# Spreading six routing parts of VectorE over eight expert tiles

## What was changed

The six routing parts of the second half (steps 15 to 20) sat behind tiles 7, 8, 9, 10, 11 and 12. They now sit behind tiles 7, 8, 10, 11, 13 and 14, and tiles 9 and 12 carry none. The steps that follow move along: TensorE's transposes of the coefficients (step 22) from tile 13 to 15, ACT's copy of them (step 21) from 15 to 17, and DVE's step 13 from tile 17 to 18.

```diff
-        MOE_PE = {4: 12, 5: 13, 13: 22}
-        MOE_ACT = {3: 5, 5: 10, 6: 12, 7: 14, 15: 21}
-        MOE_DVE = {1: (4,), 2: (5,), 3: (6, 7, 8), 4: (10,), 7: (15,), 8: (16,), 9: (17,), 10: (18,), 11: (19,), 12: (20,), 17: (13,)}
+        MOE_PE = {4: 12, 5: 13, 15: 22}
+        MOE_ACT = {3: 5, 5: 10, 6: 12, 7: 14, 17: 21}
+        MOE_DVE = {1: (4,), 2: (5,), 3: (6, 7, 8), 4: (10,), 7: (15,), 8: (16,), 10: (17,), 11: (18,), 13: (19,), 14: (20,), 18: (13,)}
```

## What the kernel has to compute

```python
scores = jax.nn.sigmoid(x @ gate_weight.T)            # 32 experts
sc = scores + gate_bias
# the 2 best of 4 groups of experts, then the 6 best experts in them
...
tw = tw / (tw.sum(-1, keepdims=True) + 1e-20) * ROUTED_SCALE
g = jnp.einsum('th,ehi->tei', x, w_gate)
u = jnp.einsum('th,ehi->tei', x, w_up)
eo = jnp.einsum('tei,eih->teh', jax.nn.silu(g) * u, w_down)
cw = (jax.nn.one_hot(topidx, E, dtype=x.dtype) * tw[..., None]).sum(1)
routed = jnp.einsum('te,teh->th', cw, eo)
...
out = routed + shared + ANCHOR_ALPHA * anchor         # 16 anchors, one per token
```

## The kernel as it stood

| What | Value |
|---|---|
| Time, median of 3 runs | 515.41 us (515.35 to 516.38) |
| Profiled execution | 513.01 us, span 511.1 us |
| Busy over the span: PE, DVE, ACT, POOL | 93%, 76%, 71%, 42% |
| 430 to 452 us of the trace (22.00 us): PE, DVE busy | 15.84, 20.91 us |
| 478 to 511.1 us (33.10 us): PE, DVE busy | 28.75, 20.37 us |
| First gate matmuls of two tiles in a row | start at 459.47 and 461.43 us |
| Granted TensorE clock from 409 us to the end | 1.00 |

### Its profile

The page is one execution under the profiler, slowest core; times in us unless marked ns, Lnnn a source line. Parts: engine busy times, 40 slices in busy tenths (PEclk is TensorE's granted clock), DMA queues, the critical chain, the costliest instruction groups (busy, mean ns, idle before and its releaser), DMA issues.

```text
span 511.1 us, 11132 instructions
## 1 busy us (share of the span) xinstructions
PE 474.2 (93%) x4372; PEld 305.2 (60%) x4372; DVE 390.6 (76%) x866; ACT 363.1 (71%) x662; POOL 213.2 (42%) x205
## 2 busy tenths in 40 slices
PE   7799899999989999999999999899899998779896
PEld 3335466666667765566666556576577665346564
DVE  4796999988665779875897997768855577986764
ACT  4645699999867765578998557778799866346453
POOL 5985978998510155400103551011000045256454
PEclk9999999999999999999999999999999999999999
DMA  8953213223265000003000000000089000019900
GB/s 274 176 100 68 63 29 44 43 42 63 42 126 103 1 1 1 1 2 107 1 1 1 2 1 2 1 1 2 12 194 217 4 2 1 1 41 206 199 1 21
DMA packets 48308, 28.09 MB, mean 55 GB/s; under 512 B 35740, under 2 KB 41344, under 8 KB 48128
## 3 DMA queue, kind: packets, MB, share of 16 engines
q1 hardware_dynamic: 46048, 23.50, 22.7%
q10 hardware_dynamic: 2208, 3.88, 2.2%
HBM read 19.90 MB, written 0.79 MB: 40 GB/s over the span
## 4 chain that ended last, share of the span: by engine, by line
PE 62%; DVE 23%; ACT 6%; issue 3%; DMA 3%; POOL 1%; SPq 0%; POOLq 0%; ACTq 0%; DVEq 0%
PE acc L1401 7%; PE acc L1402 6%; PE acc L1403 6%; PE bk L1332 6%; PE sco L1367 6%; PE sco L1368 6%; PE sco L1369 6%; DVE p_lo L900 5%; DVE mx L904 3%; DVE mx L858 2%; ACT p_hi L683 2%; ACT p_f L684 2%; DMA cols<-in_L_xattn_bk_dram 2%; PE sco L1289 1%; PE bk L1564 1%
## 5 line engine op out<-in xcount | busy, mean ns | idle before, releaser
L900 DVE TENSOR_TENSOR p_lo<-p_f,p_hi 128x512 f16<-128x512 f32 x141 | 102.7, 742 | 42.0 <-ACT p_f L684 41.6
L904 DVE TENSOR_REDUCE mx<-bk 128x1 f32<-128x512 f32 (+1 forms) x156 | 97.0, 661 | 14.0 <-PE bk L1332 13.7
L459 POOL TENSOR_TENSOR p_lo<-p_f,p_hi 128x512 f16<-128x512 f32 x63 | 75.1, 1196 | 52.6 <-ACT p_f L684 52.6
L495 POOL TENSOR_TENSOR p_lo<-p_f,p_hi 128x512 f16<-128x512 f32 x42 | 49.2, 1174 | 106.8 <-ACT p_hi L749 106.8
L683 ACT ACTIVATE p_hi<-sco 128x512 f16<-128x512 f32 (+1 forms) x102 | 60.8, 596 | 40.4 <-PE sco L1369 34.2
L683 ACT ACTIVATE p_hi<-sco,ck 128x512 f16<-128x512 f32 (+1 forms) x102 | 70.5, 691 | 26.6 <-PE sco L1369 24.1
L1401 PE MATMUL acc<-h_val,p_hi 128*128 128x128 f16 (+1 forms) x408 | 74.1, 220 | 7.1 <-DVE p_lo L900 4.5
L1401 PE MATMUL acc<-c_val,p_hi 128*128 128x129 f16 (+1 forms) x408 | 74.6, 220 | 4.2 <-DVE p_lo L900 2.7
L1402 PE MATMUL acc<-c_val,p_hi 128*128 128x128 f16 (+1 forms) x408 | 74.5, 220 | 0.0
L1403 PE MATMUL acc<-c_val,p_lo 128*128 128x129 f16 (+1 forms) x408 | 74.4, 219 | 0.0
L1402 PE MATMUL acc<-h_val,p_hi 128*128 128x128 f16 (+1 forms) x408 | 74.0, 220 | 0.0
(11 more groups left out here) (304 smaller groups left out, 1181.9 us busy)
## 6 DMA issues: line engine op xcount, KB each, us to landing
ctx_nat<-cw_rows SPq DMA_DIRECT2D x2, 1024.0 KB, 13.4
h_val<-cw_rows SPq DMA_DIRECT2D x2, 1024.0 KB, 13.6
ctx_nat<-in_ctx_dram ACTq DMA_DIRECT2D x2, 512.0 KB, 7.5
ctx_nat<-in_ctx_dram ACTq DMA_DIRECT2D x1, 1024.0 KB, 8.9
ctx_nat<-cw_rows SPq DMA_DIRECT2D x2, 512.0 KB, 5.7
c_val<-cw_rows SPq DMA_DIRECT2D x2, 512.0 KB, 18.2
h_val<-cw_rows SPq DMA_DIRECT2D x2, 512.0 KB, 5.9
h_key<-cw_rows SPq DMA_DIRECT2D x2, 512.0 KB, 19.1
```

Of the source, the lines that this page charges most:

```text
L459: nc.gpsimd.tensor_tensor(p_lo[:, c % GRP, :], p_f[:, c % GRP, :], p_hi[:, c % GRP, :], ALU.subtract).then_inc(sem("p_low_pool"), 1)
L495: nc.gpsimd.tensor_tensor(p_lo[:, s, :], p_f[:, s, :], p_hi[:, s, :], ALU.subtract).then_inc(sem("hid_lo"), 1)
L900: V.tensor_tensor(p_lo[0:n, s, :], p_f[0:n, s, :], p_hi[0:n, s, :], ALU.subtract).then_inc(sem("p_low"), 1)
L904: V.reduce_max(mx[:, j, g:g + 1], bank[:, 0:n], axis=AX.X).then_inc(sem("mx"), 1)
```

## Expected

DVE was taken to bound the experts while carrying the second half's routing, TensorE afterwards. Coefficients two bare tiles later (2 x 1.32 = 2.6 us) delay the end: 515.4 + 2.6 = 518.0 us, 8 times in 10 between 517.0 and 519.2 us.

## Measured

Run time went up by 0.54%.

The change makes the kernel slower: 519.25 us (median of 20 runs, 516.10 to 525.63) against 515.92 us for the kernel before (20 runs, 512.86 to 520.32). Three of the changed kernel's 20 runs, of 524.5 to 525.6 us, lay over 1.5% above its fastest and are left out of the ratio. The ratio is 1.0054, 95% interval 1.0031 to 1.0076; on 515.9 us that is +2.8 us (1.6 to 3.9). Timed a second time, the changed kernel gave a ratio of 1.009 (1.006 to 1.012), 519.70 us against 515.73 us. Single executions of one kernel spread over 7 to 10 us, so the traces are compared stretch by stretch.

The account below looks back on a forecast made before the run.

Parts of the forecast that it names:

- the prediction's core: Second half's experts: tile 25 waits for its coefficient rows to return from DRAM, so later coefficients move it from 475.01 to about 477.7 us.
- Behind tile 25 nothing changed: Experts after tile 25: the same TensorE-bound tiles follow, so the end moves by the full 2.6 us.
- The wait's cause: Ahead of tile 25 (4.27 us idle DVE) and probably tile 21 (2.89 us, named as ACT's): the coefficient transfer's landing.
- the change leaves the work as it is: Second half's routing: work unchanged, so coefficients come only two bare tiles later, 2 x 1.32 = 2.6 us.
- TensorE, 1.3 us ahead until then: Before tile 25: two tiles run at DVE's 1.32 us instead of TensorE's 1.96 us, a 1.3 us lead lost in the wait.
- Nothing shortens the transfers: Coefficients' way through DRAM to tile 25: transfers ran alone before and run alone after, so their time stays.

## Afterwards

### Why the direction was right and the stretch undersized

**The main cause: the coefficients of the second half are ready later, and its tiles wait for them.** The routing's result is transposed, written to DRAM and read back before tile 21 (the first group) and tile 25 (the second) can use it. The wait for it was already on the chain that ended last in the kernel before, with 2.48 us ahead of tile 25; in the changed kernel that chain holds 3.55 us ahead of tile 21 and 2.92 us ahead of tile 25. That was the prediction's core, and it held: tile 25 follows the write to DRAM after 20.4 us in the changed kernel and after 20.8 and 21.6 us in two traces of the kernel before. Behind tile 25 nothing changed, as predicted: 32.85 us to the last result before, 32.86 us after. With the transposes and ACT's copy moved by two tiles and DVE's routing untouched, the write left 3.95 us later and the stretch from the start of the routing to the last result grew from 78.43 to 81.83 us. With the wait for these rows taken away in both kernels (the second half read the first half's coefficients) it is 76.38 us without the change and 76.91 us with it, so only 0.53 us of 3.3 to 4.1 us does not come through the rows.

**The wait's cause was read rightly, twice.** The idle time ahead of tile 25, which no engine ended, was taken for a transfer; so was the one ahead of tile 21, though the profile named ACT. Without the transfers the first is gone and the second falls from 2.89 to 0.92 us.

**The term that was mis-sized: "the change leaves the work as it is".** The prediction moved the coefficients by two bare tiles, that is two tiles without a routing part at 1.32 us each, 2.6 us. They moved by 4.48 us: 2.7 us for the tiles, and 1.83 us because DVE's routing instructions met more of GpSimd's subtractions. GpSimd's subtraction for a bare tile follows its neighbour's after 1.32 us (they begin at 440.34 and 441.66 in the changed kernel), and the routing part behind it is held up by both; one addition of the routing (L1154) took 1.20 us instead of 0.29 us. With the subtractions of tiles 7 to 14 cut from 512 to 8 columns, the coefficients came after 18.47 us instead of 23.62 us, bare tiles and all; 3.3 us of this difference had been in the kernel before as well. The Trainium skill's page "SBUF — State Buffer", section "Who interferes with whom", has this rule: "A DVE instruction with two SBUF inputs contends with a GpSimd instruction that reads SBUF". The trace agrees: L1154, with two inputs in SBUF, goes from 0.29 to 1.20 us and ends 0.15 us after GpSimd's subtraction.

**"TensorE, 1.3 us ahead until then" failed with it.** The prediction held that the change by itself, without the late coefficients, gains 1.3 us. The bare tiles do cost DVE less than TensorE (1.32 against 1.96 us each), but 1.83 us of longer instructions eat the 1.3 us: without the transfers the changed kernel is 0.53 us slower, not 1.3 us faster.

**"Nothing shortens the transfers" was nearly right.** From the write to tile 25 it took 0.4 to 1.2 us less in the changed kernel (20.44 us, against 20.80 and 21.59), which gave some of the 4.48 us back. Why is open.

**The sum.** 4.48 us later, less 0.4 to 1.2 us of shorter transfers, is 3.3 to 4.1 us; the forecast was +2.6 us. The timed runs say +2.8 us (1.6 to 3.9) and, the second time, 0.9% or 4.6 us (3.1 to 6.2). The two timings and the traces have 3.3 to 3.9 us in common. The forecast of 518.0 us, from a base of 515.4 us that came out at 515.9 us, lies 1.3 us under the measured median of 519.25 us, which is at the upper end of the stated range (519.2 us). That +2.6 us comes so near the first +2.8 us is partly luck: by the traces the routing's finish was put 1.9 us too early, and the shorter way from the write to tile 25 hid part of that.

### What to carry to other kernels

Before spreading work out, ask who uses its result and when: here the 20 to 22 us from the write of the coefficients to the first tile that waits for its rows made the routing's finish matter, and not the load of the engine that does it. A wait ahead of the use that no engine ends, or one put down to an engine that had long been done, is the mark of such a deadline. And when instructions of DVE and GpSimd share SBUF, moving them changes their lengths: take no duration from the row of another schedule without looking at what GpSimd does beside it.

### What the runs showed of the hardware

- DVE instructions of 0.17 to 0.42 us took up to 1.29 us when a GpSimd subtraction of 1.16 us ran beside them, also one with a single input (L1151, a scalar operation of 128x16, 0.43 instead of 0.17 us). An addition that had begun 0.15 us before the subtraction kept its 0.29 us (L1154 at 436.62 in the kernel before, the subtraction at 436.77). A reduction was not touched: L1150 took 0.21 us at 440.85 in the middle of the subtraction that began at 440.34, as it did alone. The same section of the Trainium skill's page "SBUF — State Buffer" counts `tensor_scalar` among the operations that can take the shared ports and says that `tensor_reduce` never contends on this chip; both agree with these rows.
- Executions of one kernel differ before the experts begin: part 15 started at 429.43 and 431.75 us in the two traces of the kernel before and at 432.99 and 436.63 us in those of the changed one, whose program is the same up to there. Most of it arises in the first 45 us: ACT's copy of the transposed weights, which waits for TensorE, began at 34.19, 37.91, 37.53 and 41.18 us in these four. The later it began, the lower TensorE's granted clock had been: from 12 to 32 us of the trace its mean was 1.00, 0.83, 0.91 and 0.74 in these four, with 0.50 (1.2 GHz) from 20 to 24 us in the second and from 24 to 28 us in the fourth. From 440 to 500 us it was 1.00 (2.4 GHz) in all four. TensorE was busy for 1.41, 2.06, 0.00 and 0.17 of the 4 us from 12 us on; what the low clock costs apart from such idle time is not shown, nor why the executions differ. Nothing points to the change as the cause of the late starts: nine executions of the changed kernel whose mean granted clock was 0.993 have a median of 519.87 us and twenty such of the kernel before 516.16 us, and these 3.7 us lie within the 3.3 to 4.1 us by which the stretch from part 15 on differs.
- From the start of the 128 KB write of the coefficients to the first read it took 2.96 and 3.09 us in the kernel before, and 2.32 to 2.33 us in the four other traces in which the rows are read back after it. The same bytes are written to the same place; why the times differ stays open.
